# Partitions as 8 channels of 16 states, and rows of dt and u stored twice

### What is the reference?

```python
def _ssm_dir(xs, conv_w, conv_b, xproj_w, dt_w, dt_b, A_log, D_skip):
    xc = jax.nn.silu(_causal_depthwise_conv(xs, conv_w, conv_b))
    x_dbl = xc @ xproj_w
    dt, B_ssm, C_ssm = jnp.split(x_dbl, [DT_RANK, DT_RANK + D_STATE], axis=-1)
    dt = jax.nn.softplus(dt @ dt_w + dt_b)              # batch, time, 512 channels
    A = -jnp.exp(A_log)                                 # 512 channels, 16 states
    dA = jnp.exp(dt[..., None] * A)
    dBu = dt[..., None] * B_ssm[:, :, None, :] * xc[..., None]
    def step(h, inp):
        dAt, dBut, ct = inp
        h = dAt * h + dBut
        return h, jnp.einsum('bdn,bn->bd', h, ct)
    ...
```

### What does the change do?

A partition becomes channel x 16 + state. Each row of dt and u is stored in two copies (the index h), and copy h of channel c is read by the partitions 16c + 8h to 16c + 8h + 7. With 128 partitions divided over 16 DMA engines in runs of eight, each engine reads one row eight times, where it read eight rows once each. Of the stores, each of the four per group now writes 128 KB in 64 rows of 2 KB, not 64 KB in 32 rows. The B and C rows are spread in the other order, the 0/1 matrix of the state sum follows the new order, and the copy that reordered A_log falls away.

```diff
@@ -300,7 +300,7 @@
         lob = area(HD, rows=1)
         rep16, heads_of, channel_of = area(P, rows=HD), area(HPC), area(CT)
         bd, bdv = [area(HPC, 2 * L), area(HPC, 2 * L)], area(HPC, HD)
-        a_log, a_log_nc = area(P), area(P)
+        a_log = area(P)
 
         psum = ctx.enter_context(nc.psum_tensor("banks", [P, 8, T], F32))
 
@@ -309,7 +309,7 @@
         kept_zs = scratch("kept_zs", (B, P, DT, T))
         kept_xc = scratch("kept_xc", (B, 2, P, DT, T))
         kept_z = scratch("kept_z", (B, 2, P, DT, T))
-        kept_dt, kept_u = scratch("kept_dt", (NG, NQ, CT, 2, T)), scratch("kept_u", (NG, NQ, CT, 2, T))
+        kept_dt, kept_u = scratch("kept_dt", (NG, 2, QG, CT, 2, 2, T)), scratch("kept_u", (NG, 2, QG, CT, 2, 2, T))
 
         s_fold, s_mid, s_w = sem("fold_weights_loaded"), sem("front_weights_loaded"), sem("weights_loaded")
         s_xin, s_out = sem("x_loaded"), sem("out_stored")
@@ -552,20 +552,24 @@
             def store_dt(g):
                 sp.wait_ge(G.sem, G.at("dt", g))
                 for r in range(QG):
-                    sp.dma_start(blocks_of(kept_dt[g], r), dt[L * r:L * r + L]).then_inc(s_kept_dt, 16)
+                    sp.dma_start(blocks_of(kept_dt[g], r), twice(dt[L * r:L * r + L])).then_inc(s_kept_dt, 16)
 
             def store_u(g):
                 sp.wait_ge(G.sem, G.at("u", g))
                 for r in range(QG):
-                    sp.dma_start(blocks_of(kept_u[g], r), u[L * r:L * r + L]).then_inc(s_kept_u, 16)
+                    sp.dma_start(blocks_of(kept_u[g], r), twice(u[L * r:L * r + L])).then_inc(s_kept_u, 16)
 
             def blocks_of(kept, r):
 
-                return kept[r // 2::2, :, r % 2]
+                return kept[r // 2, :, :, :, r % 2].rearrange("o c h t -> (o c) h t")
+
+            def twice(rows):
+
+                return rows.unsqueeze(1).to_broadcast([L, 2, T])
 
             def over_states(kept, q):
 
-                return kept[q].rearrange("c e t -> c (e t)").unsqueeze(0).to_broadcast([DS, CT, 2 * T])
+                return kept[q % 2, q // 2].rearrange("c h e t -> (c h) (e t)").unsqueeze(1).to_broadcast([DS, CT, 2 * T])
 
             def spread_u(K):
                 g, q = divmod(K, NQ)
@@ -590,11 +594,11 @@
                 sp.wait_ge(s_rows[s], 16 * (b + 1))
                 if gd >= 2:
                     sp.wait_ge(G.sem, G.at("dBu", last_of(gd - 2)))
-                sp.dma_start(bt[:, gd % 2], rows_bc[b, s, 0:DS].unsqueeze(1).to_broadcast([DS, CT, T])
+                sp.dma_start(bt[:, gd % 2], rows_bc[b, s, 0:DS].unsqueeze(0).to_broadcast([CT, DS, T])
                              ).then_inc(s_bt[gd % 2], 16)
                 if gd >= 2:
                     sp.wait_ge(V.sem, V.at("hc", last_of(gd - 2), 1))
-                sp.dma_start(ct[:, gd % 2], rows_bc[b, s, DS:2 * DS].unsqueeze(1).to_broadcast([DS, CT, T])
+                sp.dma_start(ct[:, gd % 2], rows_bc[b, s, DS:2 * DS].unsqueeze(0).to_broadcast([CT, DS, T])
                              ).then_inc(s_ct[gd % 2], 16)
 
             drain(beside(None, 0))
@@ -893,7 +897,7 @@
                             ).then_inc(V.sem, V.mark("heads_of"))
             v.wait_ge(E.sem, E.at("mt17"))
             v.tensor_copy(mt17, psum[0:17, 0, 0:HD]).then_inc(V.sem, V.mark("mt17"))
-            v.tensor_reduce(channel_of, ident[:, :].rearrange("p (n c) -> p c n", c=CT), AX.X, ALU.max
+            v.tensor_reduce(channel_of, ident[:, :].rearrange("p (c n) -> p c n", n=DS), AX.X, ALU.max
                             ).then_inc(V.sem, V.mark("channel_of"))
             v.wait_ge(V.sem, V.at("channel_of"))
             v.tensor_copy(w_sum[:, :].rearrange("p (o x) -> p o x", x=L + CT)[:, :, 0:CT],
@@ -925,8 +929,6 @@
                 advance(front, 4)
             advance(front, LAT_N + ATT_N - 1 - 4 * 3 * CK)
             v.wait_ge(s_w, LOADED)
-            v.tensor_copy(a_log_nc.rearrange("p (n c) -> p n c", c=CT), a_log.rearrange("p (c n) -> p n c", n=DS)
-                          ).then_inc(V.sem, V.mark("a_log"))
             v.wait_ge(A.sem, A.at("rates"))
             v.tensor_scalar(neg_a[:, :, :, :], neg_a[:, :, :, :], -1.0, None, ALU.mult).then_inc(V.sem, V.mark("neg_a"))
             drain(front)
@@ -1702,8 +1704,8 @@
 
             front = beside(None, 0)
             advance(front, MERGE_N + LAT_N + ATT_N)
-            pe.wait_ge(V.sem, V.at("a_log"))
-            turn(psum[:, SB[4], 0:P], a_log_nc, "a_log")
+            pe.wait_ge(s_w, LOADED)
+            turn(psum[:, SB[4], 0:P], a_log, "a_log")
             pe.wait_ge(G.sem, G.at("wq", 2 * CK - 1))
             for k in range(CK):
                 for i in range(2 * F // P):
```

### What did one profiled run look like?

The page is one execution under the profiler, slowest core; times in us unless marked ns, Lnnn a source line. Parts: engine busy times, 40 slices in busy tenths (PEclk is TensorE's granted clock), DMA queues, the critical chain, the costliest instruction groups (busy, mean ns, idle before and its releaser), DMA issues.

```text
span 3996.0 us, 40839 instructions
## 1 busy us (share of the span) xinstructions
PE 2887.9 (72%) x12937; PEld 1483.6 (37%) x12937; DVE 3106.3 (78%) x4262; ACT 1991.3 (50%) x3811; POOL 1954.8 (49%) x1115
## 2 busy tenths in 40 slices
PE   7874867588757897678875887668966788756426
PEld 4531433245413453244432454234532344313103
DVE  5346888797978879698787978788796987869665
ACT  3543655347553575446653465534754366534332
POOL 2015753555445645447435564446444474446562
PEclk9986988799878998789987999789987899877658
DMA  3018886966587765968569575777658686598891
GB/s 89 1 49 204 204 201 177 238 162 172 140 226 187 196 164 146 242 159 213 143 175 237 154 183 139 214 192 190 156 145 239 162 211 156 145 245 207 204 220 37
DMA packets 225817, 691.30 MB, mean 173 GB/s; under 512 B 35774, under 2 KB 47169, under 8 KB 219457
## 3 DMA queue, kind: packets, MB, share of 16 engines
q1 hardware_dynamic: 225600, 688.68, 67.6%
HBM read 603.65 MB, written 84.93 MB: 172 GB/s over the span
## 4 chain that ended last, share of the span: by engine, by line
PE 31%; DVE 28%; POOL 12%; issue 10%; DMA 10%; ACT 6%; SPq 2%; POOLq 0%; ACTq 0%; DVEq 0%
PE banks L1392 13%; DVE banks L948 8%; POOL sb_arena L1079 7%; PE banks L1584 6%; DMA sb_arena<-kept_u 5%; PE banks L1397 4%; DVE sb_arena L955 4%; PE banks L1662 3%; PE banks L1560 3%; DMA kept_u<-sb_arena 2%; DVE sb_arena L657 2%; ACT banks L1360 2%; DVE sb_arena L662 2%; DVE sb_arena L667 2%; DVE sb_arena L671 2%
## 5 line engine op out<-in xcount | busy, mean ns | idle before, releaser
L1079 POOL TENSOR_TENSOR sb_arena<-sb_arena 128x1024 f32<-128x1024 f32 x512 | 1206.7, 2361 | 1161.1 <-PE banks L1662 576.9
L948 DVE TENSOR_TENSOR_SCAN banks<-banks,sb_arena 128x512 f32<-128x512 f32 x999 | 1170.6, 1216 | 355.8 <-ACT banks L1360 286.6
L1360 ACT ACTIVATE banks<-sb_arena,sb_neg_a 128x512 f32<-128x512 f32 x1024 | 665.2, 682 | 1245.8 <-DVE sb_arena L955 846.4
L1662 PE MATMUL banks<-sb_arena,sb_w_sum 128*32 128x512 f32 x2048 | 336.0, 726 | 525.3 <-DVE sb_arena L955 373.9
L955 DVE TENSOR_TENSOR sb_arena<-banks,sb_arena 128x512 f32<-128x512 f32 x999 | 636.3, 677 | 0.0
L1397 PE MATMUL banks<-sb_ident,sb_arena 128*128 128x128 f32 (+1 forms) x2083 | 355.7, 294 | 372.0 <-POOL sb_arena L989 176.6
L1126 ACT ACTIVATE sb_arena<-banks 128x512 f32<-128x512 f32 (+2 forms) x720 | 357.3, 515 | 452.5 <-PE banks L1397 309.9
L1397 PEld LDWEIGHTS banks<-sb_ident,sb_arena 128*128 128x128 f32 (+1 forms) x2083 | 239.2, 147 | 586.8 <-POOL sb_arena L989 181.3
L806 DVE TENSOR_REDUCE sb_nmax<-banks 128x1 f32<-128x512 f32 (+3 forms) x352 | 223.8, 637 | 253.8 <-PE banks L1587 253.4
L1584 PE MATMUL banks<-sb_arena 128*128 128x384 f32 (+3 forms) x1024 | 371.0, 478 | 26.2 <-POOL sb_arena L1006 20.5
L1392 PE MATMUL banks<-sb_w_gu,sb_arena 128*128 128x352 f32 x1024 | 357.4, 499 | 5.5 <-ACT sb_arena L1126 5.5
(11 more groups left out here) (132 smaller groups left out, 4065.5 us busy)
## 6 DMA issues: line engine op xcount, KB each, us to landing
sb_arena<-kept_dt SPq DMA_DIRECT2D x512, 512.0 KB, 7.3
sb_arena<-kept_u SPq DMA_DIRECT2D x512, 512.0 KB, 6.4
kept_xc<-sb_arena SPq DMA_DIRECT2D x16, 1024.0 KB, 4.9
kept_z<-sb_arena SPq DMA_DIRECT2D x16, 1024.0 KB, 5.2
sb_arena<-kept_xc SPq DMA_DIRECT2D x64, 256.0 KB, 7.7
kept_dt<-sb_arena SPq DMA_DIRECT2D x256, 64.0 KB
kept_u<-sb_arena SPq DMA_DIRECT2D x256, 64.0 KB
sb_arena<-kept_z SPq DMA_DIRECT2D x63, 256.0 KB, 6.5
```

The source lines that it names most:

```text
L948: v.tensor_tensor_scan(products if e == 1 and shared(K) else factors, factors, products, 0.0, ALU.mult, ALU.add).then_inc(V.sem, V.mark("s ...
L1079: nc.gpsimd.tensor_tensor(dBu[K % SLOTS], rows_u[K % US], bt[:, gd % 2].unsqueeze(1).to_broadcast([P, 2, T]), ALU.mult).then_inc(G.sem, G. ...
L1360: nc.scalar.activation(psum[:, e], rows_dt[K % RS][:, e], ACT.Exp, scale=neg_a[:, s, m, j:j + 1]).then_inc(A.sem, A.mark("dA", K, e))
L1662: mm = pe.matmul(psum[r:r + L, YB], w_sum[:, L * o:L * o + L], dBu[k % SLOTS][:, e], start=(o == 0), stop=(o == QG - 1))
```

### How long did it take before?

| | before |
|---|---|
| median of 3 runs | 3992.01 us (3982.46 to 3997.59) |
| profiled execution | 3997.83 us, span 3996.0 us |
| PE / DVE / ACT / POOL busy | 72% / 78% / 50% / 49% |
| queue q1 | 225600 packets, 688.68 MB, 67.6% of 16 DMA engines |
| loads spreading dt and u | 512 each, 512 KB each |
| stores of dt and u | 256 each, 64 KB each |
| granted TensorE clock, mean | 0.857 |

### What was predicted before the run?

VectorE's work and hand-overs were taken to hold most of the scan units' chain, DMA being a part-time limit. 3992 - 33 - 15 + 10 gave about 3955 us; keeping two thirds of the gain gave 3965, range 3890 to 4020.

### What happened to the run time?

About level: a run takes 0.27% less time than it did.

The kernel after takes 3981.26 us (median of 20 runs, 3970.29 to 3988.23), the kernel before in the same measurement 3992.22 us (20 runs). The ratio is 0.9973, with a 95% interval from 0.9963 to 0.9982: faster by 11 us, clear of the noise, and less than the 0.5% that "faster" stood for in the forecast. The profiled execution has a span of 3985.4 us.

What follows compares the result with a forecast made beforehand.

Steps and rivals of the forecast that it cites:

- reading one row per engine makes the packets a fifth quicker: Spreading loads of u in the scan units: less crowding on few rows, landing in about 5.4 us, not 6.4.
- the term of 33 us: Spreading loads of u, about 212 us on the chain: quicker packets take 33 us off it.
- the 15 for dt and queueing: Loads of dt and less DMA queueing in the scan units: perhaps 15 us more gained.
- twice the bytes stored cost 10 us: Stores in the scan units: about 0.8 us more per set, on the chain some 12 times, 10 us lost.
- too few to count: Loads of the B and C rows, and the A_log copy: given no cost in the sum.
- the 48 us forecast: Loads of u and dt in the scan units: 33 us from quicker packets, 15 from dt loads and less queueing.
- VectorE's work and hand-overs hold most of it: Chain of the scan units: mostly VectorE, with u's spreading loads 5% and stores of u 2%.
- The rival named beside the forecast: Spreading loads: repeated reads of one row land 1.5 us later, kernel about 4050 us; slower by over 0.5% had 0.18.

### Why was the prediction wrong?

The kernel was expected at 3965 us, in a range from 3890 to 4020, faster by more than 0.5% in the likeliest case. It took 3981.3 us against 3992.2: inside the range, in the forecast direction, with 11 us of the expected 27. The agreement in direction is an accident, since the step that carried the forecast failed.

**The main cause of the measured gain**, the number of DMA engines that a store uses, was not in the forecast. Each of the 512 stores of dt and u used 4 DMA engines before, because its 32 rows went to 4 separate blocks of 8 rows in DRAM; with the rows in one run it uses 16. With that order of rows alone, one copy, and every load and partition as before, the kernel ran at 0.9813 of the time of before, 75 us faster. With the full change but its stores put back on 4 engines it ran at 1.0533, 4203.0 us. The full change got the division over 16 engines in passing, because the new layout in DRAM lets the blocks run together.

**Step that failed: "reading one row per engine makes the packets a fifth quicker".** It was inferred from spreading loads at 241 GB/s beside weight loads at 323 GB/s, taken as crowding on a few rows. The kernel after shows 240 GB/s in the same stretch, loads that land after 6.5 us and not the forecast 5.4, and 494.3 us of GpSimd's waits for u where there were 498.2. Alone on an idle machine the old order moved 235 GB/s and the new one 232. Against a kernel with the same doubled stores and the old order of partitions and loads, the full change lands its loads no sooner (6.5 and 7.7 us against 6.4 and 7.6). So the term of 33 us, and the 15 for dt and queueing, found nothing to stand on. ScalarE's wait for dt did fall, from 398.8 to 335.7 us, but with the wider stores alone it fell further, to 294.3 us. The two rates had been compared across transfers that differ in more than how often a row is read; in the traces the weight loads move mostly in packets of 1 to 2.8 KB and the spreading loads in packets of 4 KB, and a spreading load reads each row 16 times in the old order and each of its two copies 8 times in the new one. What makes the weight loads faster was not tested.

**Step that was mis-sized: "twice the bytes stored cost 10 us".** With the stores already on 16 engines, the second copy (with the rows read then 8 KB apart and not 4) moves the ratio from 0.9813 to 0.9936, 49 us. The forecast counted only the stores' own landing on the chain, at 0.8 us a set, for which it named no row. The traces show two more places. SyncE spends 316 us on issuing the 512 stores where it spent 237, and the loads of dt land after 7.6 us and not 7.1 (those of u after 6.4 in both). GpSimd's wait for u goes from 442.0 to 482.6 us, and 36 of these 41 us lie at the first unit of a group, whose load follows the stores; ScalarE's wait for dt goes from 294.3 to 359.4. How the 49 us divide between the longer issue and the fuller engines was not tested.

**Step that was left out as "too few to count": the B and C rows.** Read with the 8 channels outermost, their 32 loads use 8 engines instead of 16. Of two kernels with the doubled stores, the old partitions and each of these loads cut in two, the one whose halves use 8 engines took 3987.0 us and the one whose halves use 16 took 3964.5, 22 us for 32 loads. GpSimd's waits for u are 29 us longer in its trace and ScalarE's for dt 37 us, those for the B rows themselves only 4 us. Why so few loads hold the others up so long stays open.

**The sum in measured terms:** stores on 16 engines -75 us, second copy +49, new partition order with the B and C loads on 8 engines +15, together -11 us. Of the last term the B and C loads explain all that can be resolved (22 us in their own pair of kernels). That leaves -7 us for the new order of the dt and u loads, with an uncertainty of about 10 us: it is not told apart from nothing, and it is well short of the 48 us forecast.

**A reading of the chain.** The forecast said that VectorE's work and hand-overs hold most of it. The profile of the kernel before has 31% for TensorE and 28% for VectorE. No term of the sum hung on this.

**Why 4 engines cost so much.** The two kernels above show that the order of the stored rows is the cause, and the packet counts that it changes the number of engines. The rows' places in DRAM change with it; but the B and C loads, which read the same rows on 8 engines or on 16, also cost time on fewer. The path is read from the traces. SyncE issues all transfers in order and holds the first load of a group until the group's stores are in DRAM. With the stores spread, and every load left in shape and size, this hold fell from 157.3 to 75.4 us and the time to issue the 512 stores from 306 to 237 us. The loads themselves landed after the same time as before (6.4 us for u; 7.1 against 7.3 for dt), but the waits for them fell from 498.2 to 442.0 us (u) and from 398.8 to 294.3 us (dt), and 40 of the 56 us for u lie at the first unit of a group. With doubled stores on 4 engines the hold was 326.9 us, the issue 451 us, and the waits 704.9 and 626.0 us; there the loads landed later too, after 6.9 and 8.8 us. Which part of the 75 us is the stores' landing and which their issue was not separated. In the full change the issue took 314 us, no less than before, so its 11 us cannot come from the issue. The granted clock went with the waits, 0.857 before, 0.867 with the stores spread and 0.838 with doubled stores on 4 engines, and TensorE's busy time with it (2887.9, 2866.2 and 2932.1 us), so a part of each difference may reach the time through the clock.

The mean DMA share hides it: 67.6% in the kernel before, 69.8% in the one that is 75 us faster, 67.0% in the one that is 213 us slower.

The Trainium skill, "DMA: Bandwidth & Descriptors", section "Why a DMA increments its semaphore by 16 and not by 1", states that the engines of a transfer are as many, up to 16, as divide the slowest dimension on both sides, and the lowest-numbered ones. The packet counts of these traces agree with the number: exactly 12 small packets per store more when 4 blocks of 8 become a run of 32 (225600 to 231744 for 512 stores), and 8 fewer per B or C load. No run here shows which engines they are. That page alone would have told, from the diff, that the stores widen and the B and C loads narrow.

The rival named beside the forecast, that an engine reading one row eight times in succession gains nothing or loses, so that loads land 1.5 us later, was right that nothing is gained and wrong in its price: alone on the machine, 232 against 235 GB/s is 1%, where it had taken 1.5 us on a landing of 6.4 us.

### What carries over to other kernels?

Before costing a change of layout, look at the outermost dimension of both sides of each transfer: one of 4 or 8 left transfers on 4 or 8 of the 16 engines here, and much of the cost showed up in the waits for other, wide transfers issued behind them, while the mean DMA share barely moved. The time that the issuing engine spends on a transfer belongs in the sum as well. Packet counts per transfer, in a pair of traces, show the number of engines used. A bandwidth gap between two kinds of transfer is no evidence for one cause until the suspected one has been varied alone; and when a change bundles several edits, the smallest of them may be worth more than the whole, as a reordering of rows was here.

### What did the runs show of the hardware that was not expected?

- Loads in which each of the 16 groups of eight partitions read one 4 KB row of DRAM of its own, eight times, moved 232 GB/s alone on the machine; with all 16 groups reading the same eight rows they moved 235 GB/s. Sharing rows among the groups showed no cost.
- Four stores of 32 rows of 2 KB took 4.59 us alone when each ran on 4 engines and 3.05 us on 16, 1.5 us apart. Amid the other traffic, with two such sets in each of 64 groups, the same difference was worth 75 us, 1.2 us per group.
- The issue of four such stores also got shorter alone, 2.62 us to 1.75 us of SyncE's time, and 2.53 us when each row was stored twice. In the kernel the median issue of one store of u took 582 ns on 4 engines, 424 ns on 16, and, with every row stored twice, 596 ns on 16 and 1112 ns on 4.
